# Attention kernel with two passes: pass one runs two half batches ahead of pass two in place of three

**Profile.** The page is one execution under the profiler, slowest core; times in us unless marked ns, Lnnn a source line. Parts: engine busy times, 40 slices in busy tenths (PEclk is TensorE's granted clock), DMA queues, the critical chain, the costliest instruction groups (busy, mean ns, idle before and its releaser), DMA issues.

```text
span 276.0 us, 8796 instructions
## 1 busy us (share of the span) xinstructions
PE 226.9 (82%) x3184; PEld 163.2 (59%) x3184; DVE 189.0 (68%) x593; ACT 154.2 (56%) x304; POOL 120.7 (44%) x207
## 2 busy tenths in 40 slices
PE   0896259277979999999999999998768899999950
PEld 0454035256656767777667776665333499999950
DVE  3786666998867688897979979262557056667650
ACT  7494413414656566667666686776220288888810
POOL 8300766470023151363653627473764014545460
PEclk9997959687999999999999999999997999999995
DMA  5445989853965092653920000398016323333200
GB/s 166 98 98 185 156 217 271 229 184 56 141 99 122 15 151 38 101 96 88 134 62 2 26 22 6 84 385 302 1 41 194 95 61 100 99 98 93 87 13 0
DMA packets 31846, 30.47 MB, mean 110 GB/s; under 512 B 11852, under 2 KB 27025, under 8 KB 30972
## 3 DMA queue, kind: packets, MB, share of 16 engines
q1 hardware_dynamic: 28411, 21.86, 35.0%
q0 software_dynamic: 2656, 6.71, 7.1%
q10 hardware_dynamic: 737, 1.35, 2.5%
HBM read 19.91 MB, written 10.18 MB: 109 GB/s over the span
## 4 chain that ended last, share of the span: by engine, by line
PE 52%; DVE 19%; DMA 6%; issue 6%; SPq 5%; ACT 4%; POOL 3%; DVEq 2%; ACTq 1%; POOLq 0%
PE ps_all L1232 7%; PE ps_all L1199 6%; PE ps_all L1256 6%; DVE top L881 6%; PE ps_all L1426 5%; PE ps_all L1435 4%; PE ps_all L1164 4%; PE ps_all L1269 3%; DVE probs L818 3%; DMA QQ<-shift_a 2%; PE ps_all L1224 2%; PE ps_all L1251 2%; PE ps_all L1228 2%; PE ps_all L1174 2%; PE ps_all L1203 2%
## 5 line engine op out<-in xcount | busy, mean ns | idle before, releaser
L881 DVE TENSOR_REDUCE top<-ps_all 128x6 f32<-128x384 f32 (+1 forms) x128 | 73.2, 617 | 17.7 <-PE ps_all L1203 17.1
L667 ACT ACTIVATE probs<-ps_all 128x896 f32<-128x896 f32 x64 | 58.6, 917 | 23.6 <-PE ps_all L1224 22.2
L1199 PE MATMUL ps_all<-K,QQ 100*64 100x128 bf16 (+3 forms) x512 | 43.2, 272 | 6.9 <-DVE w L830 4.9
L594 POOL DMA_INDIRECT out<-probs x23 | 22.6, 984 | 35.3 <-DVE probs L1112 33.7
L1232 PE MATMUL ps_all<-QQ,K 100*64 100x256 bf16 (+3 forms) x512 | 34.2, 240 | 3.2 <-DVE shift_b L895 2.0
L516 POOL TENSOR_SCALAR Vz<-v_all,side 128x128 f32<-128x128 f32 x32 | 19.0, 604 | 34.0 <-PE ps_all L1251 34.0
L1203 PE MATMUL ps_all<-causal,ident_bf 128*64 128x128 bf16 x256 | 29.7, 227 | 0.4 <-issue 0.4
L1199 PEld LDWEIGHTS ps_all<-K,QQ 100*64 100x64 bf16 x512 | 22.4, 115 | 12.2 <-DVE top L881 5.9
L1097 DVE TENSOR_TENSOR probs<-ps_all,cols 128x512 f32<-128x512 f32 x23 | 15.9, 692 | 19.8 <-PE ps_all L1426 18.9
L1224 PE MATMUL ps_all<-ident_bf,causal 128*64 128x128 bf16 x256 | 29.0, 223 | 0.0
L1232 PEld LDWEIGHTS ps_all<-QQ,K 100*64 100x64 bf16 x512 | 20.7, 111 | 13.5 <-issue 7.1
(11 more groups left out here) (171 smaller groups left out, 439.1 us busy)
## 6 DMA issues: line engine op xcount, KB each, us to landing
probs<-xs_scr SPq DMA_DIRECT2D x23, 129.0 KB, 2.1
QQ<-q_scr SPq DMA_DIRECT2D x7, 416.0 KB
q_scr<-w POOLq DMA_DIRECT2D x12, 192.0 KB, 6.0
w<-in_w SPq DMA_DIRECT2D x1, 2048.0 KB, 10.2
QQ<-q_scr SPq DMA_DIRECT2D x14, 128.0 KB
K<-k_scr SPq DMA_DIRECT2D x8, 192.0 KB
k_scr<-w POOLq DMA_DIRECT2D x6, 192.0 KB, 5.8
x_sb<-in_x SPq DMA_DIRECT2D x4, 256.0 KB, 4.0
```

Of the source, the lines that this page charges most:

```text
L594: pool.indirect_dma_start(out=out, out_offset=bass.IndirectOffsetOnAxis(ap=yg[v][:, C:C + 1].bitcast(U32), axis=0), in_=yg[v][:, 0:C], in_ ...
L667: act.activation(probs[:, k, :].rearrange("p (a t) -> p a t", a=2)[:, :, 0:BW], pb(2 + 2 * (k % 2), 2).rearrange("p (a t) -> p a t", a=2)[ ...
L881: dve.tensor_reduce(top[:, hf % 2, j, to], pb(at[i])[:, 0:64 * n].rearrange("p (g k) -> p g k", k=64), AX_X, ALU.max).then_inc(s_red, 1)
L1199: pe.matmul(pb(bank)[rows, col:col + 64 * (u + 2)], q[:, 64 * u:64 * u + 64], k[:, 0:64 * (u + 2)], start=(col == 0), stop=False, skip_gro ...
```

**Timings so far.**

| what | value |
| --- | --- |
| time, median of 3 runs | 280.64 us (278.52 to 280.77) |
| the profiled execution | 277.77 us, span 276.0 us |
| PE busy | 226.9 us, 82% |
| DVE (VectorE) busy | 189.0 us, 68% |
| ACT (ScalarE) busy | 154.2 us, 56% |
| PE busy, 50 to 55 us | 1.48 us, granted clock 0.59 |
| PE busy, 80 to 160 us | 79.1 us, granted clock 1.00 |
| PE busy, 160 to 180 us | 19.05 us, granted clock 1.00 |
| pass one, two steps of half batch 2, in front of the loop | 60.18 to 61.42 us |
| first matmul of pass two | 63.39 us |

**Reference program.**

```python
q, k, v = _heads(x @ Wq + bq), _heads(x @ Wk + bk), _heads(x @ Wv + bv)
att = where(causal, einsum('bhqd,bhkd->bhqk', q, k) * scale, -inf)
y = softmax(att) @ v
y = y + softmax(qc @ kc * scale) @ vc          # qc of x, kc and vc of the context
x = x + tanh(g_xattn) * (y @ Wp + bp)          # x was normalised before
idx = argmax(router_probs); gates = max(router_probs)
h = relu(norm(xt) @ W1[idx] + b1[idx])
x = x + tanh(g_ffn) * (h @ W2[idx] + b2[idx]) * gates
```

**Patch.** Pass one of half batch 2 leaves the front of the loop, and `body(b)` runs half batches 2b+2 and 2b+3 in place of 2b+3 and 2b+4. The shift of half batch 2b+1 is now made at step 1 of body b, in place of step 5 of body b-1, and that of half batch 2b+2 at step 5 of body b, in place of step 1. Body 6 runs two half batches of pass one in place of one. SyncE's program is the same.

```diff
@@ score_banks
-            if isinstance(hf, int) and hf < 3:
+            if hf < 2:
@@ ScalarE, body
-                    if m and k in (3, 7) and 2 * b + 3 + k // 4 < 2 * B:
-                        maxima(2 * b + 3 + k // 4)
+                    if m and k in (3, 7):
+                        maxima(2 * b + 2 + k // 4)
-                    if m and k == 1:
-                        shift1(2 * b + 2)
+                    if cur and k == 1:
+                        shift1(2 * b + 1)
                     if m and k == 5:
-                        shift1(2 * b + 3)
+                        shift1(2 * b + 2)
@@ ScalarE, in front of the loop
             maxima(1)
-            shift1(1)
-            maxima(2)
@@ VectorE, body
-                        reduce(2 * b + 3 + k // 4, k % 4)
+                        reduce(2 * b + 2 + k // 4, k % 4)
-                    if p1a and k == 1:
-                        shift2(2 * b + 2)
+                    if b < B and k == 1:
+                        shift2(2 * b + 1)
                     if p1a and k == 5:
-                        shift2(2 * b + 3)
+                        shift2(2 * b + 2)
                     if (p1a and k == 3) or (p1b and k == 7):
-                        maxima(2 * b + 3 + k // 4)
+                        maxima(2 * b + 2 + k // 4)
-            for hf in range(3):
+            for hf in range(2):
-            body(6, True, True, True, True, False)
+            body(6, True, True, True, True, True)
@@ TensorE, pass2
-                    pe.wait_ge(s_red, 2 * (9 + g) + 2)
+                    pe.wait_ge(s_red, 2 * (6 + g) + 2)
@@ TensorE, body
                     if p1a and k < 4:
-                        pass1(2 * b + 3, b + 1, 1, k)
+                        if k == 0:
+                            pe.wait_ge(s_ldq[(b + 1) % RING], 16 * NLQ * ((b + 1) // RING + 1))
+                            pe.wait_ge(s_ldk[(b + 1) % RING], 16 * NLK * ((b + 1) // RING + 1))
+                            if b < 3:
+                                pe.wait_ge(s_zero[b + 1], 2)
+                        pass1(2 * b + 2, b + 1, 0, k)
                     if p1b and k >= 4:
-                        if k == 4:
-                            pe.wait_ge(s_ldq[(b + 2) % RING], 16 * NLQ * ((b + 2) // RING + 1))
-                            pe.wait_ge(s_ldk[(b + 2) % RING], 16 * NLK * ((b + 2) // RING + 1))
-                            if b < 2:
-                                pe.wait_ge(s_zero[b + 2], 2)
-                        pass1(2 * b + 4, b + 2, 0, k - 4)
+                        pass1(2 * b + 3, b + 1, 1, k - 4)
-                    if p1a and k == 1:
-                        max_T(2 * b + 2)
+                    if cur and k == 1:
+                        max_T(2 * b + 1)
...
-                            pe.wait_ge(s_n2, 3)
-                        max_T(2 * b + 3)
+                            pe.wait_ge(s_n2, 2)
+                        max_T(2 * b + 2)
@@ TensorE, in front of the loop
-            for hf in range(3):
...
+            for hf in range(2):
...
-            pe.wait_ge(s_n2, 2)
+            pe.wait_ge(s_n2, 1)
-            body(6, True, True, True, True, True, False)
+            body(6, True, True, True, True, True, True)
```

More of the change, by code:

```diff
@@ L1343, in body @@
                     if prev2 and k == 2:
-                        if p1a:
-                            pe.wait_ge(s_n2, 2 * b + 3)
+                        if cur:
+                            pe.wait_ge(s_n2, 2 * b + 2)
                         elif prev:
@@ L1353, in body @@
                             pe.wait_ge(s_zT, b - 1)
-                        elif p1a:
-                            pe.wait_ge(s_n2, 2 * b + 3)
+                        elif cur:
+                            pe.wait_ge(s_n2, 2 * b + 2)
                         o_T(2 * b - 1)
@@ L1372, in body @@
                         if p1a:
-                            pe.wait_ge(s_n2, 2 * b + 4)
+                            pe.wait_ge(s_n2, 2 * b + 3)
                         else:
@@ L1380, in _ @@
             pe.wait_ge(s_abias, 1)
-            for hf in range(3):
[L1382 to L1386, removed]
+            pe.wait_ge(s_ldq[0], 16 * NLQ)
+            pe.wait_ge(s_ldk[0], 16 * NLK)
+            pe.wait_ge(s_zero[0], 2)
+            pe.wait_ge(s_vc, 1)
+            for hf in range(2):
                 if hf == 1:
@@ L1390, in _ @@
                 for j in range(4):
-                    pass1(hf, hf // 2, hf % 2, j)
+                    pass1(hf, 0, hf, j)
                     if hf and j == 1:
-                        if hf == 2:
-                            pe.wait_ge(s_n2, 1)
-                        max_T(hf - 1)
-            pe.wait_ge(s_n2, 2)
+                        max_T(0)
+            pe.wait_ge(s_n2, 1)
             body(0, False, False, False, True, True, True)
```

**After the run.** New time over old: 1.0958, so slower.

The changed kernel takes 307.02 us (306.03 to 307.73), the kernel before 279.88 us beside it: a ratio of 1.0958 (95% interval 1.0898 to 1.1018), 27.1 us slower. The profiled execution took 307.24 us, its span is 305.5 us, 29.5 us more than before. PE is busy for 238.1 us in place of 226.9, with the same 3,184 matmuls, and idle for 67.4 us (305.5 - 238.1) in place of 49.1. So TensorE's matmuls took 11.2 us longer in all, and 18.3 us more went to waiting.

A forecast was written before the change was run, and what follows sets the result against it. It took TensorE to bound the loop, with batch starts also hanging on shift rows behind loads on SyncE's queue. Terms 1.0 + 3.2 + 2.3 + 0.5 gave 7 us, taken as 5.5: 286 us, range 282.5 to 290.5.

The forecast's parts named there:

- What bounds the loop, and where the change bites: Loop: bound by TensorE, but each batch's start also needs first-half shift rows that travel behind a later batch's load.
- Why the rows wait: Loop: shift rows queue on SyncE behind a later batch's load; batch 1's landed 6.8 us after issue, at 79.0.
- The wait in each of batches 1 to 4: Batches 1 to 4: 17.5 us to the rows' landing against a 16.4 us period, about 0.8 us each, 3.2 us.
- my sum: Whole kernel: 1.0 + 3.2 + 2.3 + 0.5 = 7 us slower, taken as 5.5 since some stalls may be smaller.
- The landing: Batches 1 to 4: the next batch's first-half rows land 3.3 us after the load ahead of them is issued.
- The second half's rows: Batches 1 to 4: their shift is made at the batch's second step, 5.5 us after its start.
- The front of the loop: Before the loop: about 2.5 us of TensorE removed, start near 61 instead of 63.4; swallowed, with 1 us lost by batch 1.
- The half batch that moves into batch 6: Batch 6: gets the half batch the front lost, while TensorE is busy throughout, costing 2.3 us.
- Batch 7: Last batch, with no pass one: reaches its second half sooner than the rows, costing 0.5 us.
- The way to a faster kernel: Rows land without queueing behind loads, the front's 2.5 us stay won, batch 6 absorbs most: 278 us; faster by over 1%: 0.06.

**Why the prediction had the direction and not the size.**

The main cause of the 27.1 us: with pass one a half batch less ahead, the shift rows of a batch's second half are made in that batch, and SyncE's load of a later batch's queries and keys, which stands behind them, starts 7.8 to 8.5 us into batches 1 to 4. It used to start 1.0 to 2.3 us ahead of the batch, as the scores of the batch before were finished. The load is then still on the DMA engines when the rows of the next batch's first half are issued; these land only when it is through, and TensorE waits: 24.8 us in all, where it waited 1.3. In the changed kernel the rows landed 0.2 to 0.7 us after the load's last piece. Delaying nothing but this load in the kernel before gave 304.87 us (300.73 to 306.67) in place of 278.57. Without the loads of batches 4 to 7 the changed kernel took 287.05 us and the kernel before 279.99, so 20 of the 27.1 us are theirs.

- **What bounds the loop, and where the change bites.** I had said that each batch's start hangs on rows that queue behind the load of a later batch. That held: TensorE's wait for the first half's shift rows went from 1.3 us to 24.8.
- **Why the rows wait.** I put it down to SyncE's queue. With the rows issued by GpSimd the kernel still took 307.00 us. What holds them is the transfer in flight: from GpSimd's queue they took 2.1 and 3.5 us to land without a load and 4.9 to 7.4 us beside one.
- **The wait in each of batches 1 to 4, 0.8 us by my sum.** This is the step that failed. From a batch's start I had 5.5 us to the issue of its second half's rows, 1.2 for them, 7.5 to issue the load and 3.3 to the landing of the next batch's rows: 17.5 us against a period of 16.4. Batch 1 measured 7.2 us from its start to the issue of its second half's rows, 1.3 us for them, 7.8 us for the load, and 6.0 us from there to the landing of the next rows: 22.3 us. Two terms were too small:
  - The landing, 3.3 us by me, was 6.0 (6.0 to 7.0 in the four batches). I had guessed it from where the DMA share fell in the kernel before, and set aside the one landing that its chain had measured, 6.8 us. It was too small for the kernel before as well: by the landing events in that trace these rows landed 4.4 to 6.4 us after their issue, 3.6 to 6.3 us ahead of the batch that needs them. The change moved the load back by 8.9 to 10.8 us against this slack, which leaves 4.5 to 5.3 us a batch; batches 1 to 4 grew by 4.3 to 6.2. With 6.0 to 6.8 in the sum the sum comes to 20.2 to 21.0 us, 3.8 to 4.6 us over the period in each of the four batches.
  - The second half's rows, 5.5 us by me, went out at 7.2 (6.6 to 7.2). The granted clock is 0.50 to 0.57 for 4 us behind each wait, so the two steps that make the rows take longer, and the load behind them slips further. With matmuls of no use put into the waits of batches 1 to 5 the clock stayed at 1.00 there, the rows went out at 4.7 to 5.9 us, and the kernel took 300.38 us in place of 307.02. I had left the clock out.
- **The front of the loop.** I had the loop start near 61 and batch 1 start 1 us late. It started at 62.77, because the first rows landed only at 62.64, 5.2 us after their issue. By the landing events, the load of batch 2 (until 60.0) and GpSimd's stores of projected queries and keys (until 62.3) were in flight beside them, and even in the kernel before the first rows had landed only at 61.1. TensorE had been idle for 6.2 us and ran at a granted clock of 0.50 in the first 4 us of batch 0; the second rows went out at 67.89 where I had 64.5, and batch 1 began 3.4 us late, with 1 us by me.
- **The half batch that moves into batch 6, 2.3 us by me,** made it 1.4 us longer. Batch 7, for which I had 0.5 us, is 1.1 us longer.
- **The way to a faster kernel,** the front's 2.5 us won and kept, needed rows that don't wait for loads. Another queue did not give them (307.00 us), and without the loads of batches 4 to 7 the kernel was still 7.1 us slower: 3.7 in batch 0, where the load of batch 3 was kept, 1.5 in batch 1 at a granted clock of 0.88 behind it, 2.4 in batches 6 and 7, less 0.6 in front, by the starts of the batches in the two traces.

So of 7 us in my sum (5.5 in the forecast) and 27.1 measured, nearly all that was missing lies in batches 0 to 4: 4.1 and 20.8 us measured, 4.2 in my sum. The forecast of a slower kernel came from the right path, the load in front of the rows; its size rested on a landing that no row had shown.

**What to carry to other kernels.**

When work moves to a later step, follow the queue that issues what it makes: everything that stands behind it moves too. Here a small transfer on the critical path landed when the large one in flight was through, whichever engine issued it; count the gaps between loads, and see whether every small transfer has one. A wait that repeats at each turn of a loop took its price in the granted clock too, and the slower steps behind it made the next rows later. So take the landing that the trace measured, and run the sum for the second turn.

**What the runs showed of the hardware.**

- The landing of the second of two transfers of 8 KB, counted from its issue: from SyncE's queue 1.94 and 1.97 us with no load in flight and, over all runs, 2.2 to 7.5 us behind one, the shortest where the load was nearly through; from GpSimd's queue 2.1 and 3.5 us without, 4.9 to 7.4 us beside one. Beside a load they landed within 1.0 us of its last piece in five kernels: the one before, the changed one, and those with the load behind the rows, the load late, and the rows from GpSimd.
- A gap of 4.0 us in which PE ran nothing (its last matmul of batch 1 ended at 101.0, the next began at 105.02) was followed by 4 us at a mean granted clock of 0.57, most of them at the lower level of 1.2 GHz: 48 matmuls in 4.0 us, then 87 in 4.1 us at 1.00, the level of 2.4 GHz. Over the whole kernel the same matmuls took 11.2 us more. The Trainium skill, page "TensorE: Matmul & The Clock Gate", section "Why this matters for your kernels", tells of throughput drops behind idle gaps between bursts of matmuls; by that rule the trace agrees, with 0.57 behind the gap and 1.00 in batches 1 to 5 where the gaps were filled.
- Filler matmuls won 6.6 us (307.02 to 300.38) though TensorE still had to wait for the same rows: what they changed in the traces is the granted clock of the steps behind each wait, 1.00 in place of 0.50 to 0.57. In batch 5, with no load behind it, that was worth 1.3 us (18.2 to 16.9).
